# The order of SyncE's loads in a graph kernel: weight records ahead of source codes and destination rows

## The diff under test

In SyncE's function for one group, the block that loads the weight records, with the semaphore waits in it, stands ahead of the loads of source codes and destination rows (or edge features). Before, it was the last of the group. No load, semaphore or buffer is added or taken away.

```diff
             def superblock(r, i, h, b, k, kh, q, mb, qh, more):
+                if k is not None:
+                    sp.wait_ge(s.low_v, L_ROWS)
+                    sp.wait_ge(s.st_rec, 16)
+                    for w in range(PW):
+                        lo = sp.value_load(lo_row[0:1, ds(PW * k + w, 1)], min_val=0, max_val=EP - WE)
+                        if w == 0:
+                            sp.wait_ge(s.pair_v[b], kh + 1)
+                        sp.dma_start(wrec[:, b, w * TPW:(w + 1) * TPW, :],
+                                     d_rec[ds(lo, WE), :].rearrange("(p k) f -> p k f", k=TPW)).then_inc(s.wrec[b], 16)
                 if exists(r, i + 1):
                     load_code(r, i + 1, 1 - b)
                 if r is R[0]:
...
                 else:
                     sp.wait_ge(r.pre[b], h + 1)
                     sp.dma_start(EAT[:, b, :], eattr[:, ds(256 * i, 256)]).then_inc(r.ea[b], 16)
-                if k is not None:
-                    sp.wait_ge(s.low_v, L_ROWS)
-                    sp.wait_ge(s.st_rec, 16)
-                    for w in range(PW):
-                        lo = sp.value_load(lo_row[0:1, ds(PW * k + w, 1)], min_val=0, max_val=EP - WE)
-                        if w == 0:
-                            sp.wait_ge(s.pair_v[b], kh + 1)
-                        sp.dma_start(wrec[:, b, w * TPW:(w + 1) * TPW, :],
-                                     d_rec[ds(lo, WE), :].rearrange("(p k) f -> p k f", k=TPW)).then_inc(s.wrec[b], 16)
```

## The program it belongs to

```python
def L0(h, e, src, dst, W1, b1, W2, b2):          # message network
    x = concat([h[src], h[dst], e], axis=1)
    m = relu(x @ W1 + b1) @ W2 + b2
    return segment_sum(m, dst)

def L1(x, src, dst, edge_attr, ...):             # GIN with edge features
    msg = relu(x[src] + edge_attr @ We + be)
    aggr = segment_sum(msg, dst)
    h = relu(((1 + eps_gin) * x + aggr) @ W1 + b1) @ W2 + b2
    return layernorm(leaky_relu(h, 0.2)) * gamma + beta

# L2 (3 steps) and L3 (10 steps) apply the weighted adjacency again and again:
#   x = segment_sum(norm[:, None] * x[row], col)
#   agg = segment_sum(h[s] * wn[:, None], d);  h = 0.9 * agg + 0.1 * feat_0

x = layernorm(x + L0(x, edge_weight1, src, dst, ...))
x = layernorm(x + L1(x, edge_index, edge_attr_32, ...))
x = layernorm(x + L2(x, edge_weight, edge_index))
x = layernorm(x + L3(x, edge_weight, src, dst))
```

## The kernel as it stood

| | |
|---|---|
| median of 3 runs | 3189.54 us |
| the profiled execution | 3191.05 us, span 3189.2 us |
| mean granted clock | 0.963 |
| PE busy | 2740.4 us (86%) |
| DVE busy | 1792.6 us (56%) |
| ACT busy | 415.7 us (13%) |
| POOL busy | 1161.0 us (36%) |

### Its profile

How to read it: one execution, slowest core, us unless ns; L and a number is a source line. 1 busy time by engine, 2 the same in 40 slices (tenths; PEclk the granted TensorE clock), 3 DMA queues, 4 the chain that set the end, 5 groups by cost and what they waited for, 6 DMA issues and landing times.

```text
span 3189.2 us, 59857 instructions
## 1 busy us (share of the span) xinstructions
PE 2740.4 (86%) x18663; PEld 1798.4 (56%) x18663; DVE 1792.6 (56%) x3704; ACT 415.7 (13%) x1074; POOL 1161.0 (36%) x1229
## 2 busy tenths in 40 slices
PE   6888889889888848888888888884999999999998
PEld 5567677767766736666666666663333333333333
DVE  4666666666666657777777777774865111111113
ACT  2111111111111111111111111111001000000000
POOL 4355555555555525555555555550000000000000
PEclk9899999999999979999999999996999999999999
DMA  4112111122211122222222222220999999999998
GB/s 117 25 48 48 49 48 49 48 48 48 49 44 46 40 54 64 61 61 61 61 61 61 61 62 62 61 56 2 354 363 334 343 340 351 348 354 348 356 351 276
DMA packets 376595, 447.32 MB, mean 140 GB/s; under 512 B 154575, under 2 KB 193589, under 8 KB 373290
## 3 DMA queue, kind: packets, MB, share of 16 engines
q1 hardware_dynamic: 323834, 376.76, 36.2%
q0 software_dynamic: 38784, 39.79, 5.5%
q10 hardware_dynamic: 13920, 30.00, 2.6%
HBM read 416.03 MB, written 30.36 MB: 140 GB/s over the span
## 4 chain that ended last, share of the span: by engine, by line
PE 54%; another core or an unknown queue 15%; DVE 12%; issue 12%; DVEq 4%; DMA 2%; ACT 1%; SPq 0%; ACTq 0%
PE bank L1652 26%; PE bank L1472 11%; PE bank L1495 5%; PE bank L1459 3%; PE bank L1484 3%; DVE arena L860 2%; PE bank L1625 2%; DVE arena L800 1%; DVEq L853 1%; PE bank L1448 1%; PE bank L1656 1%; DVE arena L834 1%; DVE bank L817 1%; DVE arena L821 1%
## 5 line engine op out<-in xcount | busy, mean ns | idle before, releaser
L1472 PE MATMUL bank<-arena 128*128 128x320 bf16 x6090 | 888.2, 302 | 71.3 <-issue 44.8
L1652 PE MATMUL bank<-arena 128*64 128x512 f32 (+1 forms) x4368 | 891.4, 543 | 35.6 <-DVE arena L1062 33.3
L1472 PEld LDWEIGHTS bank<-arena 128*128 128x128 bf16 x6090 | 593.4, 99 | 335.7 <-issue 62.7
L646 POOL DMA_INDIRECT arena<-d_p,arena x606 | 574.3, 948 | 516.9 <-issue 398.1
L646 POOL DMA_INDIRECT arena<-d_t,arena x606 | 573.2, 946 | 467.4 <-issue 410.5
L1652 PEld LDWEIGHTS bank<-arena 128*64 128x64 f32 x4368 | 316.5, 136 | 522.4 <-issue 465.6
L817 DVE SCALAR_TENSOR_TENSOR bank<-arena,bank 128x320 f32<-128x320 f32 x404 | 205.9, 553 | 604.1 <-remote 513.6
L1484 PE MATMUL bank<-arena 128*65 128x47 f32 x3232 | 270.0, 233 | 204.0 <-issue 196.7
L1484 PEld LDWEIGHTS bank<-arena 128*65 128x65 f32 x3232 | 242.2, 139 | 258.1 <-issue 246.2
L1495 PE MATMUL bank<-arena 128*128 128x150 f32 x2352 | 364.1, 307 | 0.2 <-issue 0.2
L1495 PEld LDWEIGHTS bank<-arena 128*128 128x128 f32 x2352 | 348.2, 204 | 5.8 <-issue 0.5
(11 more groups left out here) (200 smaller groups left out, 1628.2 us busy)
## 6 DMA issues: line engine op xcount, KB each, us to landing
arena<-d_w SPq DMA_DIRECT2D x312, 1024.0 KB, 8.7
arena<-d_code SPq DMA_DIRECT2D x203, 128.0 KB
d_w<-arena ACTq DMA_DIRECT2D x24, 1024.0 KB
arena<-in_edge_attr SPq DMA_DIRECT2D x101, 128.0 KB
arena<-d_p,arena POOLq DMA_INDIRECT x606
arena<-d_t,arena POOLq DMA_INDIRECT x606
arena<-d_rec SPq DMA_DIRECT2D x588, 4.0 KB
arena<-d_q SPq DMA_DIRECT2D x202, 11.8 KB
```

The lines of the kernel that those rows point to most:

```text
L646: g.indirect_dma_start(G[:, b, j, 0:F], None, table, bass.IndirectOffsetOnAxis(ap=idx[:, b, j:j + 1], axis=0)).then_inc(r.g[b], 16)
L1472: last = t.matmul(psY[g], SOH[:, g, a_, :], X[:, a_, z, :, :], start=a_ == z == 0, stop=a_ == SLICES - 1 and z == PARTS - 1)
L1652: last = t.matmul(banks[t_ % 4][F * (n % 2):F * (n % 2) + F, 0:w_], old[:, n, :], right, start=n < 2, stop=False)
```

## Timing with the edit

The kernel now needs 0.67% more time.

The changed kernel takes 3209.48 us (median of 8 runs, 3205.51 to 3214.67) against 3188.95 us for the kernel before on the same chip (8 runs, 3184.60 to 3192.42): a ratio of 1.0067, 95% interval 1.0056 to 1.0078. That is 20.5 us slower. The profiled execution took 3210.48 us, with a span of 3208.7 us and a mean granted clock of 0.951, against 0.963 before.

The account below looks back on a forecast made before the run. TensorE and the two engines feeding it were taken to set the pace, about 10.3 us a group. With no wait removed, a single shift of 3 to 5 us on the time before gave 3194 us, range 3182 to 3228.

Parts of the forecast that it names:

- Fetching records sooner removes no wait.: In both edge loops, VectorE never waits for records: 0.0 us idle before its first large operation on them, 196 uses.
- The rival: Unexplained loop waits hang on the records after all: 0.2 us a group, 39 us, 3150 us; faster by over 0.2% got 0.15.
- What moves is the slack of the destination rows.: First layer's loop: rows, issued one whole period before their products, would go out in a slot about when those products start.
- The first products can start 2.8 us late, with 1.6 us for the rows to land.: First layer's start: rows go out behind the first records, so products start at about 117.1 instead of 114.29 us.
- the borrowed 1.6 us: Landing time assumed for destination rows, taken from another small load: 1.6 us.
- The same sum for the steady loop: Middle of the first layer's loop: issue slot, issue time and 1.6 us landing put rows 3.3 us behind their products' start.
- One shift of the loop against SyncE, paid once, 3 to 5 us.: First layer: late rows move the loop against SyncE a single time, 3 to 5 us together with the late first codes.
- SyncE has no slack left: First layer after the shift: SyncE's cycle 0.3 us longer than TensorE's costs 29 us over 96 groups, about 3218 us.
- SyncE runs without visible waits: Observation on SyncE in the first layer before the change, given no size.
- I expect nothing in the second layer.: Second layer: one load fewer of this kind and no search in front, so no loss expected.

## Review

### Why the prediction was right in its direction and half right in its reason

The time before was 3188.95 us and after 3209.48 us, ratio 1.0067 (1.0056 to 1.0078). The forecast was 3194 us with a range of 3182 to 3228 us, and gave slower by over 0.2% the largest chance, 0.43, against 0.42 for no change. So the direction was called with hardly more weight than no change at all, which makes it luck in part, and of the 20.5 us lost the forecast time has 4 to 5 us.

**The main cause.** SyncE's list of instructions for one group fills nearly the whole time of a group in the first layer, and the change puts the destination rows, which TensorE needs soonest, behind three more address reads and three record loads. The rows then land late: TensorE's idle time before the products that read them went from 20.4 to 41.1 us, of which waits for rows were 4.5 us before and are 30.1 us after, and from its first products to its last the first layer's loop got 16.5 us longer, behind a single shift of 4.1 us at its start. Moving only the rows behind the records, with the codes where they were, gives the same loss (1.0073 of the time before); leaving the rows ahead and moving only the codes gives none (0.9995), although the chain that ended last runs through SyncE there as well. Cutting SyncE's list from three record loads to one, in the new order, brings waits for rows down to 6.1 us and makes the order free: 3170.76 us in the new and 3181.05 us in the old order on one chip, where the whole change took 1.0125 of the time before.

**"Fetching records sooner removes no wait."** Right. The first large operation on the records had 0.0 us of idle time before it, and has 0.0 us after; the small one ahead of it, which waits for their semaphore, had and has none either. The rival, that the loop's unexplained waits hang on the records, at 3150 us, did not come.

**"What moves is the slack of the destination rows."** Right. Their issue came within 2.2 us of their use, and they are the load whose lateness shows.

**"The first products can start 2.8 us late, with 1.6 us for the rows to land."** The mechanism was right, the size too small. The first products behind the search for the windows waited 3.88 us for rows. The rows took 112.28 - (109.05 + 0.65) = 2.6 us from the end of their issue to the start of the matmuls, 1.0 us more than the borrowed 1.6 us. In the middle of the loop it was 521.31 - (519.13 + 0.72) = 1.5 us, so 1.6 us fits there. The Trainium skill, "DMA: Bandwidth & Descriptors", section "Anatomy of one DMA — SWDGE (gpsimd) path", gives a fixed cost of about 2.0 us for a DMA issued by GpSimd. The two values measured here, for loads issued by SyncE, lie on either side of it. The same sum for the steady loop, rows 3.3 us late, showed no wait of that size: after the first one, the longest wait for rows was 2.2 us.

**"One shift of the loop against SyncE, paid once, 3 to 5 us."** The shift came in that size: from the last operation of the search to the first products it takes 10.2 us after and 6.1 us before, 4.1 us more. That nothing else would be lost is the step that failed. Behind the shift the loop of the first layer lost another 16.5 us, 0.17 us for each of 96 groups on average. The prediction held that once the loop had moved back against SyncE the rows would be in time again. That needs SyncE to have time left in every group, and it has next to none: two more address reads of SyncE in each group with records, with no load added and in the old order, cost 78.6 us (3267.28 against 3188.68 us). The case that the prediction named for a larger loss, "SyncE has no slack left", at 0.3 us a group and 3218 us, is what happened, at 0.17 us. It stood there as a side case, with nothing from the trace for or against it. Yet a sign was there: from 116 to 1110 us the view of SyncE's waits is empty in the kernel before. The prediction saw this ("SyncE runs without visible waits") and took no account of what it can mean: an engine that waits for nobody may have no time to spare. That nobody waited for SyncE showed only that it was in time.

**"I expect nothing in the second layer."** Right for its loop, 996.7 us before and 995.1 us after, and putting the old order back in that layer alone gained nothing that shows (1.0094 of the time before on its chip; 1017.2 us for that layer in either order, on two chips of nearly the same time before). SyncE has time there: after the change it stands before the records' semaphore for 87.9 us in that layer, at no cost. Missed was its start: edge features also stand behind the first records now. TensorE's wait for the first ones grew from 24.9 to 27.7 us, which is 2.8 of the 5.7 us lost between the layers; with the old order back in the second layer it was 24.8 us.

**What stays open.** In the main pair the waits for rows come with a lower mean granted clock of TensorE (0.963 before, 0.951 after) and 15.9 us more of its busy time (2740.4 to 2756.3 us). The clock does not carry the loss: with only the rows moved the runs had 0.936 to 0.944, the kernel before on the same chip 0.935 to 0.946, and 0.73% were lost all the same; with only the codes moved the clock was higher, 0.948 to 0.960, and nothing was gained. Of the busy time, 8.6 us were added in the first layer's loop and 7.0 us in the second layer, which lost no time. How the 0.17 us of a group comes about, when only some 22 of 96 groups show a wait for rows, wasn't taken apart. Nor is it shown whether the 2.9 us between the layers beyond the later edge features belong to the change.

### What to carry to other kernels

Before a load is moved up in an engine's list, ask which load moves down and how soon it is needed: the first place belongs to the load with the least slack, and here that was never the records. An issuing engine that neither waits nor is waited for may be just in time with nothing to spare. The check is the longest entry in its own list of waits: if it waits for nobody in a loop, its instructions are a resource like bandwidth, and fewer, larger loads (one in place of three here, 1.3% to 1.9% less time with the work of the other engines kept) can be worth more than any order. That kernel is a measurement and not yet a solution: it reads all records from the address of the first window, so two windows of three get the wrong ones.

### What the runs showed of the hardware

SyncE runs at two speeds within one group of the first layer. These are the longer pieces of the chain that ended last, after the change, around one change of speed (start and duration in us):

```profile
513.43 0.64 issue
514.12 0.69 SPq L499
514.83 0.70 issue
515.57 0.69 SPq L514
516.26 0.70 issue
516.98 0.71 issue
517.68 0.70 SPq L518
518.40 0.71 SPq L518
519.13 0.69 SPq L518
520.21 0.16 SPq L506
520.49 0.44 SPq L506
520.96 0.16 SPq L506
521.44 0.36 SPq L509
```

From 513.4 to 519.8 us every step takes about 0.7 us (0.64 to 0.71), whatever it is, the issue of a load, a register read or nothing that the profile names; then steps of 0.16 to 0.44 us follow. The slow stretch, 6.4 us of a group of 10.5 us, is most of what fills SyncE's time, and in it only the codes and the rows get out. In the kernel before, the three record loads, which have time, took 7.20 us at this place from the first issue to the end of the last, against 3.06 us at 521.44 after the change: there, the slow stretch fell on them.

```profile
510.46 7.20 SPq L521 DMA_DIRECT2D arena<-d_rec  x3
```

TensorE shows steps of the same length in the kernel before, idle times of 0.58 and 1.14 us before matmuls, put down to "issue" (from 516.29 over a weight load at 517.00 to 517.70 us they are 0.71 and 0.70 us apart):

```profile
516.29 0.27 PE bank L1448
516.56 1.14 issue
517.70 1.10 PE bank L1484 x16
```

What slows the engines in these stretches was not tried. The Trainium skill, "Runtime: NRT & Kernel Launch", section "Instruction fetch mechanics", says that a taken branch whose target is outside the fetched pages makes an engine stop for a fetch; these loops do branch, but no run here shows whether that is the reason.

The same change costs 0.67% on one chip and 1.25% on another, whose time before is 1.2% longer. The difference between the chips lies in the two loops alone: the changed kernel's first layer takes 1015.6 us on the one and 1045.1 us on the other, its second 995.1 and 1017.2 us, and the rest behind them, the products with the streamed matrix, 1038.8 and 1039.0 us. A cost that comes from an engine with nothing to spare need not carry over between chips in size.
